# Attention with a mixture of experts: small work of the attention moved from VectorE to ScalarE and GpSimd, score fills on both sides of the values, gates by tanh

**Profiler page.** One profiled execution on the slowest core, in us unless ns is written; L12 is line 12 of the kernel. 1 busy time (PEld: TensorE's weight loads), 2 busy tenths in 40 slices (PEclk: granted clock), 3 DMA queues, 4 the chain that ended last, 5 costly groups with the idle time before them and its releaser, 6 DMA issues.

```text
span 1005.2 us, 26077 instructions
## 1 busy us (share of the span) xinstructions
PE 896.5 (89%) x9354; PEld 460.3 (46%) x9355; DVE 866.6 (86%) x1696; ACT 644.2 (64%) x924; POOL 271.2 (27%) x274
## 2 busy tenths in 40 slices
PE   4789698898989999999699999989999998999977
PEld 2564233342423334343234334349999972433433
DVE  7989989999999999999599999994444459999994
ACT  6630077677667777777477777765555575777954
POOL 5650000000006773000000000002222237777672
PEclk9875589999999999999799999999999999999978
DMA  9799500221348341230303030302222241111311
GB/s 200 219 326 274 95 1 13 49 45 18 61 162 255 97 111 49 38 62 5 61 3 60 5 58 7 57 21 64 66 63 65 66 100 39 43 44 33 102 42 43
DMA packets 55537, 78.43 MB, mean 78 GB/s; under 512 B 9409, under 2 KB 33766, under 8 KB 55190
## 3 DMA queue, kind: packets, MB, share of 16 engines
q1 hardware_dynamic: 46776, 55.00, 23.5%
q0 software_dynamic: 8304, 21.64, 6.7%
q10 hardware_dynamic: 346, 0.28, 0.1%
HBM read 44.38 MB, written 32.51 MB: 76 GB/s over the span
## 4 chain that ended last, share of the span: by engine, by line
PE 49%; DVE 37%; issue 9%; ACT 2%; DMA 1%; DVEq 1%; SPq 0%; ACTq 0%
DVE half_max L907 25%; PE ps L1252 16%; PE ps L1183 11%; PE ps L1352 7%; PE ps L1361 6%; DVE xn L751 2%; ACT work L668 2%; PE ps L1231 2%; PE ps L1192 2%; DVE half_max L917 1%; PE ps L1205 1%; DVE stats L737 1%; PE ps L1165 1%; PE ps L1345 1%; PE ps L1271 1%
## 5 line engine op out<-in xcount | busy, mean ns | idle before, releaser
L668 ACT ACTIVATE work<-ps 128x1024 f32<-128x1024 f32 x512 | 496.5, 1024 | 264.7 <-PE ps L1214 167.5
L907 DVE TENSOR_REDUCE half_max<-ps 128x1 f32<-128x512 f32 x948 | 594.6, 681 | 30.6 <-PE ps L1183 14.1
L1183 PE MATMUL ps<-kf,qf 60*128 60x512 bf16 (+4 forms) x1392 | 263.7, 314 | 42.7 <-DVE half_max L907 31.9
L1252 PE MATMUL ps<-work,vg 128*32 128x512 f32 x2048 | 276.7, 612 | 0.8 <-ACT work L668 0.8
L1183 PEld LDWEIGHTS ps<-kf,qf 60*128 60x128 bf16 x1392 | 73.1, 93 | 309.0 <-DVE half_max L907 296.2
L1205 PE MATMUL ps<-qf,kf 63*128 63x512 bf16 (+4 forms) x1536 | 178.1, 310 | 12.2 <-issue 9.2
L570 POOL DMA_DIRECT2D slot_y<-slot_out x71 | 38.3, 540 | 395.1 <-DVE slot_out L1085 394.9
L710 ACT ACTIVATE work<-ps,bias_cols 128x128 f32<-128x128 f32 x284 | 81.2, 368 | 63.3 <-PE ps L1352 63.2
L1214 PE MATMUL ps<-ahead_sb,diag 64*128 64x64 f16 x1536 | 83.3, 191 | 0.0
L1205 PEld LDWEIGHTS ps<-qf,kf 63*128 63x128 bf16 x1536 | 64.9, 95 | 35.9 <-issue 12.4
L1085 DVE TENSOR_TENSOR slot_out<-ps,b_bc 128x128 f32<-128x128 f32 x71 | 20.7, 291 | 66.4 <-PE ps L1361 65.0
(11 more groups left out here) (157 smaller groups left out, 758.7 us busy)
## 6 DMA issues: line engine op xcount, KB each, us to landing
qf<-q_dram SPq DMA_DIRECT2D x64, 192.0 KB, 5.5
kf<-k_dram SPq DMA_DIRECT2D x32, 192.0 KB, 6.7
slot_x<-picked POOLq DMA_DIRECT2D x1, 4608.0 KB, 15.5
slot_in<-slot_x SPq DMA_DIRECT2D x71, 64.0 KB, 1.8
slot_y<-slot_out POOLq DMA_DIRECT2D x71, 64.0 KB, 1.8
xn<-in_L_attn_x SPq DMA_DIRECT2D x8, 512.0 KB, 5.8
vg<-v_dram SPq DMA_DIRECT2D x16, 236.0 KB, 6.8
v_dram<-work POOLq DMA_DIRECT2D x3, 944.0 KB, 8.7
```

The costliest lines, as they stand in the source:

```text
L668: nc.scalar.activation(probs[:, at % SLOTS, 2 * pair:2 * pair + 2, :].rearrange("p h q -> p (h q)"), ps[:, 2 * pair:2 * pair + 2, :].rearr ...
L907: reduce(half_max[:, hg % 2, qt * GH + h, half:half + 1], ps[:, bank, :], AX.X, ALU.max).then_inc(s_free, 1)
L1183: i = mm(bank[:, a - first:z - first], qf[rows, hg, pair, BEFORE if past else AFTER, qt * P:(qt + 1) * P], kf[rows, hg, pair, a:z], start= ...
L1252: i = mm(ps[32 * h:32 * h + 32, O_BANK, :], vg[:, hg, col:col + 32], probs[:, at % SLOTS, h, :], start=kt == 0, stop=kt == KT - 1)
```

**Timings so far.**

| | before |
|---|---|
| time, median of 3 | 1006.01 us (1005.13 to 1007.5) |
| the profiled execution | 1007.1 us, span 1005.2 us |
| TensorE busy | 896.5 us (89%) |
| VectorE busy | 866.6 us (86%) |
| ScalarE busy | 644.2 us (64%) |
| GpSimd busy | 271.2 us (27%) |
| 330 to 560 us (230 us, batches 1 and 2): PE, DVE, ACT, POOL busy | 209.7, 211.8, 162.2, 43.9 us |
| 560 to 620 us (60 us, batch 2) | 56.4, 58.2, 44.0, 0.0 us |
| 620 to 780 us (160 us, experts) | 152.1, 102.9, 100.1, 26.5 us |
| 930 to 970 us (40 us, steps without plain scores) | 32.2, 38.2, 32.9, 29.9 us |

**Reference program.**

```python
xn = layernorm(x)                                    # x: (4, 1024, 128)
qkv = (xn @ Wqkv + bqkv).reshape(B, L, 3, 16, 8)     # 16 heads of 8
scores = einsum('bqhd,bkhd->bhqk', q, k) / sqrt(8)
scores = scores + slopes[None, :, None, None] * -abs(pos_k - pos_q)
s = einsum('bhqk,bkhd->bqhd', softmax(scores), v).reshape(B, L, 128) @ Wout + bout

n2 = layernorm(xn) * gamma + beta                    # the mixture of experts, on xn
w, idx = top_k(softmax(n2 @ gate_w), 2)              # 8 experts, 2 chosen, weights normalised
h = gelu(n2 @ w1[e] + b1[e])                         # 128 -> 512
f = sum over the 2 chosen e of w[e] * (h @ w2[e] + b2[e]) + xn

out = x + s * silu(f)                                # silu(f) = f * sigmoid(f)
```

**Patch.** Negating the turned maxima and the first of their three parts move to ScalarE, the other parts to GpSimd. Copies of turned outputs move to ScalarE, dividing by the sums to GpSimd; the last ones stay on VectorE. The ring of score banks is thus read by two engines, with one semaphore each (`s_free`, `e_free`), and a plan that is worked out at build time says who reads which fill. TensorE's order in a step was: both pairs of transposed scores, plain scores of half 0 (two heads), values, plain scores of half 1 (two heads). It is now: transposed pair 0, plain half 0 (two heads), transposed pair 1, plain half 1 of one head, values, plain half 1 of the other. The gate f / (1 + exp(-f)) becomes (1 + tanh(f/2)) * f, and the factor of a half goes into the sums (the ones beside the values become twos) and into `bout`. GpSimd's loops over scatters, gathers and their weighing are dealt out over the steps; the second choice is weighed on ScalarE, into a tile of its own.

```diff
+GATHER_AT, WEIGH_AT, SECOND_AT = (1, 8, 18, 28), (7, 15, 25, 35), (16, 26, 36, 44)
+SECOND_WEIGHED_AT = (9, 17, 27, 36)
+ADDENDS_AT = FREE_AT + 5
 # GpSimd
+def split_maxima(group, reads):
+    pool.wait_ge(e_free, reads)
+    nc.gpsimd.tensor_tensor(neg_max[:], neg_max[:], max_parts[:, 0, :], ALU.subtract).then_inc(max_step, 1)
+    pool.wait_ge(max_step, 2 * group + 1)
+    nc.gpsimd.tensor_copy(max_parts[:, 1, :], neg_max[:]).then_inc(max_step, 1)
+    pool.wait_ge(max_step, 2 * group + 2)
+    nc.gpsimd.tensor_tensor(max_parts[:, 2, :], neg_max[:], max_parts[:, 1, :], ALU.subtract).then_inc(parts_ready, 1)
+def normalise(nth):
+    pool.wait_ge(recip_ready, nth + 1)
...
+    nc.gpsimd.tensor_tensor(dst.rearrange("p t (h c) -> p t h c", c=HD), out_cols[:, tiles, :, 0:HD],
+                            recip[:, tiles].broadcast_to([P, n, GH, HD]), ALU.mult).then_inc(attn_ready, 1)
+def combine_step(n):
+    for b in range(B):
+        for i in range(2 * KT):
+            if n == GATHER_AT[b] + 2 * i // 5:
+                gather(b, i // KT, i % KT)
+        if n == WEIGH_AT[b]:
+            weigh_first(b)
...
+for n in steps_of(True):
+    attention_step(MOE_AT, n, last_plan, last=True)
+    combine_step(n)
+    b, odd = divmod(n - ADDENDS_AT, 4)
+    if not odd and 0 <= b < B:
+        addends(b)
 # ScalarE
+def spread_maxima(b, plan, k, group, bank):
...
+    nc.scalar.activation(neg_max[:], ps[0:GH * KT, bank, 0:P], ACT.Identity, scale=-1.0)
+    nc.scalar.activation(max_parts[:, 0, :], ps[0:GH * KT, bank, 0:P], ACT.Identity, scale=-1.0).then_inc(e_free, 1)
+def take_outputs(b, k, nth, half):
...
+    nc.scalar.activation(out_cols[:, half * (KT // 2):(half + 1) * (KT // 2)], o[:, :, :, 0:VW],
+                         ACT.Identity).then_inc(e_free, 1)
+def weigh_second(b, j):
+    if j == 0:
+        act.wait_ge(gathered[b], 16 * 2 * KT)
+    tile = second[:, (b * KT + j) * D:(b * KT + j + 1) * D]
+    nc.scalar.activation(tile, tile, ACT.Identity, scale=choice_w[:, 1, b * KT + j:b * KT + j + 1]).then_inc(weighed, 1)
-nc.scalar.activation(gate_e[:, cols], xn2[:, cols], ACT.Exp, scale=-1.0).then_inc(gate_exp, 1)
+nc.scalar.activation(gate_e[:, cols], xn2[:, cols], ACT.Tanh, scale=0.5).then_inc(gate_tanh, 1)
 # VectorE
-v.tensor_scalar(gate_e[:, cols], gate_e[:, cols], 1.0, None, ALU.add).then_inc(gate_step, 1)
-dve.wait_ge(gate_step, n + 1)
-v.reciprocal(gate_e[:, cols], gate_e[:, cols]).then_inc(gate_recip, 1)
+v.scalar_tensor_tensor(out=xn2[:, cols], in0=gate_e[:, cols], scalar=1.0, in1=xn2[:, cols],
+                       op0=ALU.add, op1=ALU.mult).then_inc(gate_ready, 1)
 # TensorE, one step
-for p in range(2):
-    score_pair_t(*nxt, p, step + 1)
-if pair:
-    score_pair(*pair, 0, base, k, start)
-weigh_values(b, at, step)
...
-if pair:
-    score_pair(*pair, 1, base, k, start)
+score_pair_t(*nxt, 0, step + 1)
+if pair:
+    both = (2 * pair[2], 2 * pair[2] + 1)
+    scores(*pair, 0, both, b, plan, plan.at[n, "score0"])
+score_pair_t(*nxt, 1, step + 1)
+if pair:
+    scores(*pair, 1, both[0:1], b, plan, plan.at[n, "score2"])
+weigh_values(owner, at, step)
...
+if pair:
+    scores(*pair, 1, both[1:2], b, plan, plan.at[n, "score3"])
```

More of the change, by code:

```diff
@@ L24 @@
 from contextlib import ExitStack
+from dataclasses import dataclass
 import numpy as np
@@ L222, in gated_attention_moe @@
         attn_t = w2_sb[:]
+        second = w2_sb[:]
         attn_flat = attn[:].rearrange("p t c -> p (t c)")
@@ L347, in maxima_at @@
         def maxima_at(step, last):
-            return step % GSTEPS == 2 * GSTEPS - AHEAD_STEPS and not (last and step // GSTEPS == HG - 1)
+            return step % GSTEPS == MAXIMA_AT and not (last and step // GSTEPS == HG - 1)
         def output_at(step, first):
@@ L357, in ranks_at, with steps_of, row_max_at @@
             return step - RANKS_AT if routing and 0 <= step - RANKS_AT < 2 else None
-        def steps_of(b, last):
-            return [(b + n // STEPS, n % STEPS) for n in range(1, STEPS if last else STEPS + 1)]
+        def steps_of(last):
+            return range(1, STEPS if last else STEPS + 1)
+        def row_max_at(step, last):
+            return step % GSTEPS == 2 * GSTEPS - AHEAD_STEPS - 1 and not (last and step // GSTEPS == HG - 1)
         FREE_AT = STEPS - AHEAD_STEPS
@@ L367, in gated_attention_moe, with ffn_steps_by @@
         GATES = T // GATE_TILES
+        GATHER_AT, WEIGH_AT, SECOND_AT = (1, 8, 18, 28), (7, 15, 25, 35), (16, 26, 36, 44)
+        SECOND_WEIGHED_AT = (9, 17, 27, 36)
+        ADDENDS_AT = FREE_AT + 5
+        def ffn_steps_by(step):
+            return sum(at <= step for at in WEIGH_AT + SECOND_AT)
         PROJECT_AT = {}
@@ L388, in project_at, with fills_of @@
             return [PROJECT_AT[step]] if last and step in PROJECT_AT else []
+        def fills_of(n, first, last, routing):
+            at = n % STEPS
+            pair = pair_at(at, last)
+            fills = [("score0", "D"), ("score1", "D"), ("score2", "D")] if pair else []
+            if output_at(at, first):
+                fills.append(("output", "A"))
+            if ranks_at(at, routing) is not None:
+                fills.append(("rank", "D"))
+            if pair:
+                fills.append(("score3", "D"))
+            if maxima_at(at, last):
+                fills.append(("maxima", "A"))
+            return fills + [((what, seq, c), "D") for what, seq, c in project_at(at, last)]
@@ new lines, in plan_of @@
+        def plan_of(ns, start, before, last, routing):
+            at, reads = {}, [before]
+            for n in ns:
+                for name, reader in fills_of(n, n == 0, last, routing):
+                    at[n, name] = start + len(reads) - 1
+                    d, a = reads[-1]
+                    reads.append((d + (reader == "D"), a + (reader == "A")))
+            return Plan(at, [None] * start + reads, start)
+        first_reads = [(k - (k > 2 * FIRST_SPREAD), int(k > 2 * FIRST_SPREAD)) for k in range(2 * AHEAD_UNITS + 2)]
@@ new lines, in gated_attention_moe @@
+        routing_plan = plan_of(range(STEPS + 1), 2 * AHEAD_UNITS + 1, first_reads[-1], False, True)
+        routing_plan.reads[0:2 * AHEAD_UNITS + 1] = first_reads[:-1]
+        START = FILLS_0 + ROUTE_FILLS
+        middle_plan = plan_of(steps_of(False), START, (0, 0), False, False)
+        BATCH_READS = middle_plan.reads[-1]
+        assert sum(BATCH_READS) == BATCH_FILLS and len(routing_plan.reads) == START + BATCH_FILLS + 1
+        AT_START = tuple(now - batch for now, batch in zip(routing_plan.reads[-1], BATCH_READS))
@@ new lines, in attention_step @@
+            def attention_step(b, n, plan, last=False):
+                at = n % STEPS
+                hg, j = divmod(at, GSTEPS)
+                if output_at(at - 1, b == 0 and n == 1):
+                    normalise(2 * ((b + n // STEPS) * HG + hg) + j // KT - 1)
+                if maxima_at(at, last):
+                    split_maxima(b * HG + hg + 1, act_read(b, plan, plan.at[n, "maxima"]))
+            split_maxima(0, 1)
+            for n in steps_of(False):
+                attention_step(0, n, routing_plan)
+                if n == GSTEPS + KT:
+                    zero_slots()
@@ L567, in store_tiles @@
+            for n in steps_of(False):
+                attention_step(1, n, middle_plan)
+                scatter(n - 1)
+            for n in steps_of(False):
+                attention_step(2, n, middle_plan)
             def store_tiles(t, count):
@@ L599, in _, with gather @@
[L599 to L609, removed]
+            def gather(b, c, j):
+                dst, at = (xn2, second)[c], (b * KT + j) * D
+                nc.gpsimd.indirect_dma_start(
+                    dst[:, at:at + D], None, slot_y,
+                    bass.IndirectOffsetOnAxis(ap=slot_ids[:, c, b * KT + j:b * KT + j + 1], axis=0)).then_inc(gathered[b], 16)
@@ new lines, in of_batch, with weigh_first, add_second @@
+            def of_batch(a, b):
+                return a[:, b * L:(b + 1) * L]
+            def weigh_first(b):
+                pool.wait_ge(gathered[b], 16 * 2 * KT)
+                y = of_batch(xn2, b).rearrange("p (t d) -> p t d", d=D)
+                w = choice_w[:, 0, b * KT:(b + 1) * KT].unsqueeze(2).broadcast_to(wide)
+                nc.gpsimd.tensor_tensor(y, y, w, ALU.mult).then_inc(ffn_step, 1)
+            def add_second(b):
+                pool.wait_ge(ffn_step, ffn_steps_by(WEIGH_AT[b]))
+                pool.wait_ge(weighed, KT * (b + 1))
+                nc.gpsimd.tensor_tensor(of_batch(xn2, b), of_batch(xn2, b), of_batch(second, b), ALU.add).then_inc(ffn_step, 1)
@@ new lines, in add_input @@
+            def add_input(b):
+                pool.wait_ge(ffn_step, ffn_steps_by(SECOND_AT[b]))
+                nc.gpsimd.tensor_tensor(of_batch(xn2, b), of_batch(xn2, b), of_batch(xn, b), ALU.add).then_inc(ffn_ready, 1)
+            def combine_step(n):
[5 more added lines that the diff above has]
+                        weigh_first(b)
```

(154 more changed lines are left out.)

272 lines of the change are left out of this document (133 added, 139 removed).

**Predicted.** The prediction took VectorE's row maxima to bound most of the attention, with TensorE next, and VectorE's gates to stand on the chain at the end. It summed 1006 - 22 - 8 = 976 us, between 957 and 995.

**After the run.** Faster: a run takes 0.98% less time than it did.

The kernel after takes 997.32 us (median of 6 runs, 995.43 to 999.5) against 1006.27 us before, a ratio of 0.9902 (95% interval 0.9882 to 0.9922): 1% faster, and 2.3 us above the upper end of the range. The kernel before took between 1005 and 1009 us in the three sets of runs told here, so kernels are compared by their ratio to the kernel before of their own set.

The account below looks back on a forecast made before the run.

Parts of the forecast that it names:

- VectorE sets the pace of the attention: Attention: VectorE's row maxima, 0.637 us each, set the pace through most of it; a step of four takes at least 2.55 us.
- Of 33.8 us of work taken off VectorE, 22 us come through: Attention's 232 steps with four maxima: moving copies, normalising and splitting off VectorE frees at most 33.8 us; two thirds, 22 us, count.
- A third is lost because TensorE is next and the second half is filled head by head: Attention steps: not all comes through, as TensorE is the next limit some 6% away and second halves are filled head by head.
- ScalarE and GpSimd have room, and the steps of batch 3 count like the others: Attention: ScalarE (162 of 230 us busy) and GpSimd (44) can take the moved work; all 232 steps are counted alike.
- the strongest way to a slower kernel: Head-by-head fills cost TensorE 0.3 us in each of 232 steps, gathers delay ScalarE in the last batch: about 1015 us; slower 0.08.
- The gates save 8 us at the end: End of the kernel: one fused operation per gate replaces VectorE's additions and reciprocals, 10.5 us on the chain, saving about 8 us.
- The addends on GpSimd: Gates at the end: GpSimd's addends, 2.5 us an operation, may become the next wait.

**Why the prediction was wrong.**

The forecast was 976 us: 22 us less in the attention's 232 steps with four maxima and 8 us less at the gates. The kernel got faster, by 1% (0.9902), to 997.32 us. The main cause of the outcome: the gates gave 8 us, and what the moved small work gave in batches 0 to 2 was spent again in batch 3, where ScalarE and the maxima's parts wait for GpSimd's program. With the gates alone put into the kernel before, the ratio was 0.9908, that of the whole change.

Two steps failed, and the larger one is batch 3. Of the 22 us, 18.2 fall by the forecast's own count on the 192 steps of batches 0 to 2, and 3.8 on the 40 of batch 3. In the trace the stretch up to the end of the experts became 9.7 us shorter, 8.5 less than that, and the 40 steps 8.3 us longer, 12.1 us off.

- **VectorE sets the pace of the attention: right, but its floor was misread.** With each maximum taken over half of its columns the kernel after falls to a ratio of 0.942. The 2.55 us that were taken for the least time of a step of four maxima are not VectorE's least: in the kernel after, the steps without a turn (without TensorE's transposes of outputs or maxima) take 2.49 us in one half of each 16.
- **Of 33.8 us of work taken off VectorE, 22 us come through: failed by size.** In batch 1 it was 0.74 us in 16 steps, one group of heads. The sum took the groups' busy time, 11.8 us in 81 steps or 2.33 us in 16, for time on the path, and kept two thirds of it without a row that shows this share. VectorE's busy time fell by only 1.85 us, since the small operations' records overlap with the maxima beside them; and its idle time rose by 1.13 us. Some of the small work had filled time in which VectorE would otherwise have waited for TensorE: a step with a turn of outputs holds 0.6 us of TensorE's transposes, and there VectorE now stands idle for up to 0.72 us. With the old order put back and three quarters of each turn of outputs left out, 16 steps fell from 42.58 to 42.12 us.
- **A third is lost because TensorE is next and the second half is filled head by head: half right.** TensorE is next: with the maxima halved, 16 steps fell by 3.1 of 42.5 us and no further. The filling is not the reason: with TensorE's old order put back, the ratio is 0.99 and 16 steps take 42.6 us instead of 42.5. The new order makes the steps without a turn longer in one half of the 16 (2.61 us against 2.55) and shorter in the other (2.49), which cancels; why the halves differ was not found out.
- **ScalarE and GpSimd have room, and the steps of batch 3 count like the others: the step that failed most.** GpSimd's room was read from 330 to 560 us, busy for 44 of 230. In the 40 steps of batch 3 it works through 64 gathers and the weighing of what they bring, 88.8 us busy between 808 and 931, and in the kernel after it is the chain of waits from 815 to 917 us. ScalarE waited 13.1 us for its gathers in four waits, and the 40 steps took 121.9 us instead of 113.6. That GpSimd's gathers may hold ScalarE up had been named only within the strongest way to a slower kernel. With ScalarE's weighing begun 2 to 4 steps later, and two tiles a step, the waits were gone and the ratio was 0.9821 instead of 0.9902 (0.8% in the timed runs; the trace finds 4.6 us less in the 40 steps and 1.6 us more behind them). Part of the loss stayed: the splitting of the maxima, now on GpSimd, stands behind the gathers there, and TensorE waited 5.7 us for its result.
- **The gates save 8 us at the end: right.** From the first gate to the end it was 73.2 us before and 64.9 us after; with the gates alone changed it was 64.6 us. The fused operation took 1.11 us against 1.16 estimated, but that is a mean of two kinds: six took 0.69 us, and two took 2.82 and 1.95 us, while GpSimd ran wide additions and multiplications. The addends on GpSimd, named as a possible next wait, did not become one: from 930 us on the chain of waits runs through ScalarE's exponentials and TensorE, and not through GpSimd. ScalarE loaded no table for the new gates: there are three table loads in the trace before and three after, none at the gates. The Trainium skill, page "ScalarE: Activation LUTs", section "Table sets: the hidden batching unit", puts exp and tanh into one set; the trace agrees.

**What to carry to other kernels.**

Work taken off the busiest engine is worth what it takes out of that engine's cycle with its partner, not its busy time: look at what the partner does in the same steps, since a small operation that runs while the partner is occupied anyway can be nearly free, and count the union of busy times, not the sum of groups (here 0.74 us of 2.33). Work moved to an engine with room by its mean busy share waits behind whatever that engine's program has in front of it; read its timeline in the stretch where it is full (here 64 gathers in 100 us), and place the consumers' waits by when its results land, not by the count of steps. An operation that stands on the chain by itself at the end, as the long reciprocal did here, is the part whose price can be read off directly.

**What the runs showed of the hardware that I had not expected.**

- The same reduction of 128x512 from PSUM, 0.68 us by itself, can follow its predecessor at different distances: four in a burst behind a wait took 2.50 us, (2.50 - 0.68)/3 = 0.61 us apart; in the steady exchange of three banks with TensorE they were (14.02 - 0.68)/21 = 0.64 us apart before, and (17.01 - 0.68)/25 = 0.65 or (16.72 - 0.68)/26 = 0.62 us after. So the 2.55 us of a plain step before, which looks like VectorE's least time, seems to have held small waits already, although the timeline shows it as one unbroken stretch of work.
- In batch 3 of the kernel before, two small operations of VectorE took seven times as long while GpSimd ran its wide multiplications from 845.73 us on. VectorE's timeline, first there and then the same operations one group later, beside a gather of GpSimd's, and GpSimd's two multiplications:

```profile
845.91 1.87 DVE L944 TENSOR_TENSOR max_parts<-neg_max,max_parts 32x128 bf16<-32x128 f32 x1
847.71 1.97 DVE L963 TENSOR_TENSOR attn<-out_cols,recip 128x128 f32<-128x128 f32 x1
...
894.54 0.27 DVE L944 TENSOR_TENSOR max_parts<-neg_max,max_parts 32x128 bf16<-32x128 f32 x1
894.74 0.27 DVE L963 TENSOR_TENSOR attn<-out_cols,recip 128x128 f32<-128x128 f32 x1
```

```profile
845.73 1.92 POOL L593 TENSOR_TENSOR xn<-xn,choice_w 128x1024 f32<-128x1024 f32 x1 [1.70 <-DMA picked<-slot_y,slot_ids]
847.61 1.94 POOL L593 TENSOR_TENSOR picked<-picked,choice_w 128x1024 f32<-128x1024 f32 x1
```

Each of VectorE's two ends within 0.15 us of GpSimd's, and four maxima behind them, read from PSUM beside GpSimd's next addition, took their usual 2.47 us. Both short operations have two inputs in SBUF. The Trainium skill, "GPSIMD Engine Reference", section "8. Key points", says that GpSimd shares its SBUF interfaces with VectorE, with contention for instructions of two SBUF inputs; this trace agrees, with 1.87 us for 0.27. Both stood on the chain of waits, so batch 3 of the kernel before held a loss that the change took away; what GpSimd's program cost there afterwards is to that extent more than the 8.3 us by which the 40 steps grew.
- A gather of 128 rows occupied GpSimd for 0.95 us, and the next one began 0.30 us later, so 16 of them take 20 us, eight steps; GpSimd's queue was thus nearly full in the first 40 steps of batch 3, with a busy share of 28% over the whole span.
